# A gated attention and adapter kernel: larger input transfers, layer norms and sums in another place, A's first high part by a casting transfer

## Chip, cores and metric

The kernel runs on the 8 cores of one Trainium2 chip, each with 4 of the 32 batches. The time is the device time of the slowest core in microseconds; in each core TensorE (PE), VectorE (DVE), ScalarE (ACT), GpSimd (POOL) and SyncE (SP, transfers only) run their own queues and meet at semaphores.

## What is computed

x is 32 batches of 64 channels by 512, ctx 32 batches of 64 by 128.

```python
x = x + tanh(g_xattn) * attention(layernorm(x), ctx)     # over the 512
x = x + tanh(g_ffn)   * adapters(layernorm(x))

# attention: q = Wq x, k = Wk ctx, v = Wv ctx (64x64 weights)
energy = einsum('bcn,bcm->bnm', q, k) / sqrt(64)
out    = Wskip x + einsum('bnm,bcm->bcn', softmax(energy), v)

# adapters: 64 of rank 16, 16 chosen for each row
scores = xf @ Wr.T ;  G = softmax over the top 16, zero elsewhere
h      = einsum('nd,krd->nkr', xf, A)
out    = einsum('nkr,kdr->nd', h * G[:, :, None], B) * 2
```

## The kernel before

Each core has 256 rows (4 batches of 64 channels), held as two tiles t = 0, 1 of 128 rows by 512 columns, two batches to a tile. The order on each engine is written out by hand; an engine does its list in order, and a wait holds all that stands behind it.

**First stage.** The halves of x[t], the weights qk and ctx come in six transfers (L235 to L237, L324 to L326), then vs (with the two gates g in its last columns), A's first group in two halves, Wr, the rest of A, and B (L238 to L246). TensorE multiplies Wk and Wq (L804) and that product with ctx (G, L809); ScalarE copies G to SBUF (L397). VectorE takes the statistics of x[t] (L447, L452, L454), GpSimd the power for the reciprocal deviation (L269), VectorE normalises (L458). `energies(t, q)` (L670) makes for one of four column chunks q a 128x256 product with G; `largest` (L462) its two negative maxima, `exps` (L348) two exponentials with their sums, `reciprocals` (L474) and GpSimd's `divide` (L284) the softmax. `turn_prob` (L695) transposes it, `copy_pt` (L480, L355) copies it out of PSUM, `attend` (L707) multiplies with v, on top of the `skip` product (L680). `keep_busy` (L800) are matmuls of constants whose results nobody reads. PSUM has eight banks; ps_e of tile 1's chunks 2 and 3 are those of tile 0's chunks 0 and 2, so their products wait for tile 0 to be read.

**Second stage.** `add_x` adds x, `center` (L505, L362) subtracts the mean, `turn_xf` (L721) transposes, and the product's factors are split in two parts: a high part rounded to the fp32r format (`high_xft` L367, `high_a0` L337, `split_a` L331, `split_b` L342, all ScalarE) and the low rest (L511 on VectorE; `low_a0` L299, `low_a` L290, Wr's L312 and `low_b` L294 on GpSimd; the last two blocks of B, L576, on VectorE). `hidden` (L769, L774, L779) multiplies high by high, high by low and low by high in four groups g, with the router's `score` (L739) and the gates between; `project` (L647 to L649) multiplies with B in eight blocks j and, for its first tile, waits for each block of b_lo (L791).

A layer norm's rstd_f comes from `square` (L375, ScalarE) and `deviation_x1` (L278, L280, GpSimd); the gates need it.

GpSimd's list before: deviation_x(0), divide(0,0), scale_skip, divide(0,1), deviation_x(1), divide(0,2), divide(0,3), low_a0(0), divide(1,0..2), low part of Wr, low_a0(1), low_a(1), deviation_x1(0), deviation_x1(1), low_a(2), low_a(3), low_b(0..5).

Of the kernel before, what the change touches and what calls it, by code (L numbers as in the profile page):

```python
# [13 lines left out]
P = 128  # L14
# [6 lines left out]
def build_program(batches, C, N, M, K, RANK):  # L21

    TILES = batches * C // P
    CHUNKS = N // P
# [13 lines left out]
    ctx_d = dram("ctx", [P, TILES, M])  # L38
    qk_d = dram("qk", [P, 2 * P])
    vs_d = dram("vs", [P, 2 * P + 2])  # L40
# [20 lines left out]
    qk = sb("qk_sb", [P, 2 * P])  # L61
    wq_bd, wk_bd = (qk[:, n * P:(n + 1) * P] for n in range(2))
    vs = sb("vs_sb", [P, 2 * P + 2])
    wv_bd, ws_bd = (vs[:, n * P:(n + 1) * P] for n in range(2))
    g_both = vs[:, 2 * P:2 * P + 2]
# [14 lines left out]
    ctx = sb("ctx_sb", [P, TILES, M])  # L80

# [12 lines left out]
    prob_sum = per_tile("prob_sum", [P, CHUNKS, 2])  # L94
# [67 lines left out]
    x0_in = sems("x0_in", 2)  # L162
    x1_in = sems("x1_in", 2)
    ctx_in = sem("ctx_in")
    qk_in = sem("qk_in")
    vs_in = sem("vs_in")
    wr_in = sem("wr_in")
# [37 lines left out]
    a0_hi_made = sem("a0_hi_made")  # L205
# [25 lines left out]
    with stack, nc.Block() as block:  # L231

        @block.sync
        def _(sp):
            sp.dma_start(qk[:], qk_d).then_inc(qk_in, 16)  # L235
            sp.dma_start(x[0][:, N // 2:N], x_d[0, :, N // 2:N]).then_inc(x0_in[1], 16)
            sp.dma_start(x[1][:, N // 2:N], x_d[1, :, N // 2:N]).then_inc(x1_in[1], 16)  # L237
# [18 lines left out]
        def _(pool):  # L256
# [8 lines left out]
            nc.gpsimd.tensor_tensor(fold[:], ident[:, 0:K], ident[:, K:2 * K], ALU.add).then_inc(constants_made, 1)  # L265

# [41 lines left out]
            low_a0(0)  # L308
            for q in range(CHUNKS - 1):
                divide(1, q)  # L310
# [12 lines left out]
        def _(act):  # L323
            act.dma_start(x[0][:, 0:N // 2], x_d[0, :, 0:N // 2]).then_inc(x0_in[0], 16)  # L324
            act.dma_start(ctx[:], ctx_d).then_inc(ctx_in, 16)
            act.dma_start(x[1][:, 0:N // 2], x_d[1, :, 0:N // 2]).then_inc(x1_in[0], 16)  # L326
# [5 lines left out]

            def high_a0(s):

                chunks = slice(s * HALVES, (s + 1) * HALVES)
                act.wait_ge(a0_in[s], 16)
                nc.scalar.activation(a_hi[:, 0, chunks], a_raw[:, 0, chunks], ACT.Copy).then_inc(a0_hi_made, 1)  # L337
# [53 lines left out]

            act.wait_ge(zeroed, 1)
# [18 lines left out]
            nc.scalar.activation(wr_hl[:, :, 0], wr_raw[:], ACT.Copy).then_inc(wr_hi_made, 1)  # L411
# [28 lines left out]
        def _(dve):  # L440
            nc.vector.memset(g_bd[:], 0.0).then_inc(zeroed, 1)

            def statistics(t):

                for s in range(2):
                    dve.wait_ge((x0_in if t == 0 else x1_in)[s], 16)
# [25 lines left out]
            def reciprocals(t, q):  # L472
                dve.wait_ge(exp_made[t], q + 1)
                nc.vector.reciprocal(prob_rec[t][:, q, :], prob_sum[t][:, q, :]).then_inc(rec_made[t], 1)  # L474
# [169 lines left out]
        def _(pe):  # L644
# [6 lines left out]
            def value(t):  # L651
                if t == 0:
                    pe.wait_ge(vs_in, 16)
                w = nc.tensor.matmul(ps_v[:, t * P:(t + 1) * P], ctx[:, t, :], wv_bd, start=True, stop=True)
# [3 lines left out]
            def energies(t, q):  # L658
# [8 lines left out]
                if (t, q) in ((1, 2), (1, 3)):  # L667

                    pe.wait_ge(exp_made[0], 1 if q == 2 else 3)
# [85 lines left out]
            def hidden(g, n, part, chunks=range(CHUNKS)):  # L755
# [5 lines left out]
                if part == 0:  # L761
                    if first and g == 0:
                        pe.wait_ge(a0_hi_made, 2)
# [39 lines left out]
            pe.wait_ge(qk_in, 16)  # L803
# [3 lines left out]
            pe.wait_ge(ctx_in, 16)  # L807
# [101 lines left out]
```

## Time and profile before

| | |
|---|---|
| Median of 3 runs | 54.56 us (54.14 to 54.63) |
| The profiled run | 54.59 us |
| Span of its slowest core (2) | 52.7 us |
| Spans of the eight cores | 50.3 to 52.7 us |
| Busy on core 2: TensorE, VectorE, ScalarE, GpSimd | 45.3, 26.8, 25.7, 27.4 us |
| Chain that ended last | PE 70%, DVE 9%, DMA 8%, issue 4%, POOL 2% |

The span is from the first to the last instruction of a core; the run's time has 1.9 us around it. Busy shares average over two stages that differ: a first one, to about 25 us, in which engines wait for each other, and a second in which TensorE has no gap. The chain tells which of them sets the end at each moment.

### The profile page before, as it was taken

The page shows a single profiled execution, that of the slowest core. Times are in us where ns is not written, and L with a number is a line of the kernel's source. Part 1 is how long each engine was busy: PE and PEld are TensorE (multiplying, and loading weights), DVE is VectorE, ACT ScalarE, POOL GpSimd, SP SyncE. Part 2 cuts the span into 40 slices and gives each one's busy share as a digit, 9 for nine tenths or more (in the row PEclk, how much of TensorE's full clock was granted, in tenths as well). Part 3 has the DMA queues.
Part 4 walks back from the last instruction along what each step waited for, and adds up shares of the span by engine and source line. Part 5 has one row for each costly group of instructions (what it writes and reads, how often), then busy time and mean ns, then how long its engine had stood idle before and what let it go on. Part 6 is the DMA issues. An engine that isn't in the chain of part 4 may idle for free.

```text
span 52.7 us, 1184 instructions; the slowest of 8 cores (50.3 to 52.7 us)
## 1 busy us (share of the span) xinstructions
PE 45.3 (86%) x341; PEld 40.5 (77%) x341; DVE 26.8 (51%) x85; ACT 25.7 (49%) x72; POOL 27.4 (52%) x35
## 2 busy tenths in 40 slices
PE   1999899708599999994999999999999999999900
PEld 1999698504477845663799999999999999999800
DVE  0303545992435793679803899918998105012030
ACT  0192081999619954784999299525954000000000
POOL 3400040099690489994078999999999600000000
PEclk9999999999755999999999999999999999999999
DMA  0399679999999995100000000000000000410202
GB/s 0 80 293 143 126 196 289 376 331 324 299 324 330 339 324 196 37 3 0 0 0 0 0 12 0 6 0 0 0 0 0 0 0 12 145 54 27 72 0 100
DMA packets 3030, 5.84 MB, mean 111 GB/s; under 512 B 336, under 2 KB 1872, under 8 KB 3024
## 3 DMA queue, kind: packets, MB, share of 16 engines
q1 hardware_dynamic: 2592, 5.38, 33.6%
q10 hardware_dynamic: 432, 0.39, 2.4%
q8 instruction: 3, 0.05, 0.4%
q14 instruction: 3, 0.02, 0.1%
HBM read 5.24 MB, written 0.52 MB: 110 GB/s over the span
## 4 chain that ended last, share of the span: by engine, by line
PE 70%; DVE 9%; DMA 8%; issue 4%; POOL 2%; ACTq 1%; DVEq 0%; POOLq 0%
DMA ctx_sb<-ctx 8%; PE bank L670 8%; PE bank L769 8%; PE bank L779 7%; PE bank L649 7%; PE bank L647 7%; PE bank L648 7%; PE bank L774 7%; PE bank L707 4%; PE bank L695 4%; DVE minus_max L462 2%; PE bank L809 2%; DVE xf L505 2%; PE bank L739 2%; PE bank L680 2%
## 5 line engine op out<-in xcount | busy, mean ns | idle before, releaser
L647 PE MATMUL bank<-b_hi,hgt_hi 128*128 128x256 f32 x32 | 9.0, 281 | 0.0
L648 PE MATMUL bank<-b_lo,hgt_hi 128*128 128x256 f32 x32 | 9.0, 281 | 0.0
L649 PE MATMUL bank<-b_hi,hgt_lo 128*128 128x256 f32 x32 | 9.0, 281 | 0.0
L294 POOL TENSOR_TENSOR b_lo<-b_raw,b_hi 128x512 fp32r<-128x512 f32 x6 | 8.6, 1460 | 0.0
L284 POOL TENSOR_TENSOR prob_n<-prob,prob_rec 128x256 f32<-128x256 f32 x7 | 4.3, 614 | 6.2 <-DVE prob_rec L474 6.2
L290 POOL TENSOR_TENSOR a_lo<-a_raw,a_hi 128x1024 fp32r<-128x1024 f32 x3 | 7.1, 2386 | 0.0
L348 ACT ACTIVATE prob<-bank,minus_max 128x128 f32<-128x128 f32 x16 | 5.7, 370 | 2.8 <-DVE minus_max L462 2.8
L800 PE MATMUL bank<-const-bfloat16-1.0 128*128 128x128 bf16 x57 | 5.8, 279 | 1.1 <-PEq L32 1.1
L670 PE MATMUL bank<-g_bd,xn 128*128 128x256 f32 x16 | 5.6, 511 | 0.9 <-DVE xn L458 0.9
L800 PEld LDWEIGHTS bank<-const-bfloat16-1.0 128*128 128x128 bf16 x57 | 5.3, 132 | 1.2 <-issue 1.1
L648 PEld LDWEIGHTS bank<-b_lo,hgt_hi 128*128 128x128 f32 x32 | 6.0, 189 | 0.0
L649 PEld LDWEIGHTS bank<-b_hi,hgt_lo 128*128 128x128 f32 x32 | 6.0, 189 | 0.0
L647 PEld LDWEIGHTS bank<-b_hi,hgt_hi 128*128 128x128 f32 x32 | 6.0, 189 | 0.0
L581 DVE TENSOR_TENSOR result<-bank,signed_x 128x256 f32<-128x256 f32 x4 | 1.6, 425 | 7.9 <-PE bank L649 7.9
L670 PEld LDWEIGHTS bank<-g_bd,xn 128*128 128x128 f32 x16 | 3.9, 260 | 2.0 <-issue 1.2
L462 DVE TENSOR_REDUCE minus_max<-bank 128x2 f32<-128x256 f32 x8 | 3.4, 425 | 3.0 <-PE bank L670 3.0
L769 PE MATMUL bank<-xft_hi,a_hi 128*128 128x256 f32 x32 | 4.6, 285 | 0.1
L779 PE MATMUL bank<-xft_hi,a_lo 128*128 128x256 f32 x32 | 4.6, 286 | 0.0
L774 PE MATMUL bank<-xft_lo,a_hi 128*128 128x256 f32 x32 | 4.4, 281 | 0.0
L769 PEld LDWEIGHTS bank<-xft_hi,a_hi 128*128 128x128 f32 x32 | 4.1, 188 | 0.3 <-issue 0.3
L774 PEld LDWEIGHTS bank<-xft_lo,a_hi 128*128 128x128 f32 x32 | 4.1, 188 | 0.0
L779 PEld LDWEIGHTS bank<-xft_hi,a_lo 128*128 128x128 f32 x32 | 4.1, 189 | 0.0
(89 smaller groups left out, 79.7 us busy)
## 6 DMA issues: line engine op xcount, KB each, us to landing
b_raw<-b SPq DMA_DIRECT2D x4, 512.0 KB, 12.4
a_raw<-a SPq DMA_DIRECT2D x3, 512.0 KB, 9.9
a_raw<-a SPq DMA_DIRECT2D x2, 256.0 KB, 7.4
out<-result SPq DMA_DIRECT2D x4, 128.0 KB, 1.7
x_sb<-x ACTq DMA_DIRECT2D x2, 128.0 KB, 4.4
x_sb<-x SPq DMA_DIRECT2D x2, 128.0 KB, 4.9
vs_sb<-vs SPq DMA_DIRECT2D x1, 129.0 KB, 6.4
qk_sb<-qk SPq DMA_DIRECT2D x1, 128.0 KB, 2.7
```

Of the source, the lines that this page charges most:

```text
L290: nc.gpsimd.tensor_tensor(a_lo[:, g], a_raw[:, g], a_hi[:, g].bitcast(F32), ALU.subtract).then_inc(a_lo_made, 1)
L294: nc.gpsimd.tensor_tensor(b_lo[:, j], b_raw[:, j], b_hi[:, j].bitcast(F32), ALU.subtract).then_inc(b_lo_made, 1)
L348: w = nc.scalar.activation(prob[t][:, q, b, :], ps_e[t][q][:, b * M:(b + 1) * M], ACT.Exp, bias=minus_max[t][:, q, b:b + 1], accum_out=pro ...
L462: nc.vector.tensor_reduce(minus_max[t][:, q, :], ps_e[t][q][:, 0:2 * M].rearrange("p (b m) -> p b m", m=M), axis=AX_X, op=ALU.max, negate= ...
L647: nc.tensor.matmul(dst, hi_l, hi_r, start=start, stop=False)
L648: nc.tensor.matmul(dst, hi_l, lo_r, start=False, stop=False)
L649: return nc.tensor.matmul(dst, lo_l, hi_r, start=False, stop=stop)
L670: nc.tensor.matmul(ps_e[t][q][:, 0:2 * M], xn[t][:, q * P:(q + 1) * P], g_bd[:, t].rearrange("p b m -> p (b m)"), start=True, stop=True).t ...
L769: nc.tensor.matmul(dst, a_hi[:, g, c, own], xft_hi[:, c], start=n == 0 and c == 0, stop=False)
L774: nc.tensor.matmul(dst, a_hi[:, g, c, own], xft_lo[:, c], start=False, stop=False)
L779: w = nc.tensor.matmul(dst, a_lo[:, g, c, own], xft_hi[:, c], start=False, stop=n == 1 and c == CHUNKS - 1)
L800: nc.tensor.matmul(unused[:, 0:P], ones, ones, start=True, stop=True)
```

## The change

- **Transfers.** qk and ctx become one tensor qkc and one transfer (2 KB rows) on SyncE; each tile of x is one transfer (2 KB rows) on ScalarE's queue; the gates g are a transfer of their own (8-byte rows) behind them; vs loses these two columns.
- **Casting transfer.** GpSimd issues a transfer of A's first group from memory straight into the fp32r tile a_hi, behind its constants. ScalarE's two roundings (`high_a0`) go. A's first group still comes raw as well, for the low part.
- **Sums in PSUM.** The exponentials' sums go to two columns of their energies' bank, and the reciprocals read them there; three waits of TensorE on `exp_made` become waits on `rec_made`, the reciprocal's.
- **Order.** VectorE: statistics(1) ahead of normalize(0), mean(1) behind it, normalize(1) after two maxima. ScalarE: tanh ahead of the copies of G, all eight exponentials in a row, the high part of Wr behind high_xft(0,1), split_a(1) behind high_xft(1,2). GpSimd: both deviations first, then scale_skip, the divisions, low_a0(0). TensorE: eight more fillers, then two energies of tile 1, the skips of tile 0, the other two; attend(0,1) ahead of turn_prob(1,0).

```diff
 @sync
-            sp.dma_start(qk[:], qk_d).then_inc(qk_in, 16)
-            sp.dma_start(x[0][:, N // 2:N], x_d[0, :, N // 2:N]).then_inc(x0_in[1], 16)
-            sp.dma_start(x[1][:, N // 2:N], x_d[1, :, N // 2:N]).then_inc(x1_in[1], 16)
+            sp.dma_start(qkc[:], qkc_d).then_inc(qkc_in, 16)
 @gpsimd
+            pool.dma_start(a_hi[:, 0], a_d[0]).then_inc(a0_hi_in, 16)
...
             def low_a0(s):
-                pool.wait_ge(a0_hi_made, s + 1)
+                pool.wait_ge(a0_in[s], 16)
+                pool.wait_ge(a0_hi_in, 16)
...
             deviation_x(0)
-            divide(0, 0)
-            scale_skip()
-            divide(0, 1)
-            deviation_x(1)
-            divide(0, 2)
-            divide(0, 3)
+            deviation_x(1)
+            scale_skip()
+            for t in range(TILES):
+                for q in range(CHUNKS if t < TILES - 1 else CHUNKS - 1):
+                    divide(t, q)
             low_a0(0)
-            for q in range(CHUNKS - 1):
-                divide(1, q)
             pool.wait_ge(wr_hi_made, 1)
 @scalar
-            act.dma_start(x[0][:, 0:N // 2], x_d[0, :, 0:N // 2]).then_inc(x0_in[0], 16)
-            act.dma_start(ctx[:], ctx_d).then_inc(ctx_in, 16)
-            act.dma_start(x[1][:, 0:N // 2], x_d[1, :, 0:N // 2]).then_inc(x1_in[0], 16)
+            act.dma_start(x[0][:, 0:N], x_d[0]).then_inc(x_in[0], 16)
+            act.dma_start(x[1][:, 0:N], x_d[1]).then_inc(x_in[1], 16)
+            act.dma_start(g_both[:], g_d).then_inc(g_in, 16)
...
-                                             accum_out=prob_sum[t][:, q, b:b + 1])
+                                             accum_out=ps_e[t][q][:, 2 * M + b:2 * M + b + 1])
...
+            act.wait_ge(g_in, 16)
+            nc.scalar.activation(tanh_g[:], g_both[:], ACT.Tanh).then_inc(tanh_made, 1)
             act.wait_ge(zeroed, 1)
...
-            exps(0, 0)
-            exps(0, 1)
-            act.wait_ge(vs_in, 16)
-            nc.scalar.activation(tanh_g[:], g_both, ACT.Tanh).then_inc(tanh_made, 1)
-            exps(0, 2)
-            exps(0, 3)
-            high_a0(0)
-            high_a0(1)
-            split_a(1)
+            for q in range(CHUNKS):
+                exps(0, q)
             for q in range(CHUNKS):
                 exps(1, q)
-            act.wait_ge(wr_in, 16)
-            nc.scalar.activation(wr_hl[:, :, 0], wr_raw[:], ACT.Copy).then_inc(wr_hi_made, 1)
...
             high_xft(0, 0)
+            high_xft(0, 1)
+            act.wait_ge(wr_in, 16)
+            nc.scalar.activation(wr_hl[:, :, 0], wr_raw[:], ACT.Copy).then_inc(wr_hi_made, 1)
             center(1, 2)
-            high_xft(0, 1)
             high_xft(1, 0)
             high_xft(1, 1)
             high_xft(1, 2)
+            split_a(1)
 @vector
             statistics(0)
             mean(0)
+            statistics(1)
             normalize(0, slice(0, P))
             normalize(0, slice(P, N))
+            mean(1)
             largest(0, 0)
             largest(0, 1)
+            normalize(1)
             largest(0, 2)
+            reciprocals(0, 0)
             largest(0, 3)
-            reciprocals(0, 0)
-            statistics(1)
-            reciprocals(0, 1)
-            mean(1)
...
+            reciprocals(0, 1)
+            largest(1, 0)
             reciprocals(0, 2)
-            normalize(1)
+            largest(1, 1)
             reciprocals(0, 3)
-            largest(1, 0)
-            largest(1, 1)
+            copy_pt(0, 0, 0)
+            copy_pt(0, 1, 1)
             largest(1, 2)
             reciprocals(1, 0)
             largest(1, 3)
-            copy_pt(0, 0, 0)
             reciprocals(1, 1)
-            copy_pt(0, 1, 1)
+            copy_pt(0, 2, 3)
             reciprocals(1, 2)
-            copy_pt(0, 2, 3)
             reciprocals(1, 3)
 @tensor
                 if (t, s) == (1, 0):
-                    pe.wait_ge(exp_made[1], 1)
+                    pe.wait_ge(rec_made[1], 1)
...
             value(0)
             value(1)
+            keep_busy(8, bank[7])
+            for q in range(2):
+                energies(1, q)
             skip(0, 0)
             skip(0, 1)
-            for q in range(CHUNKS):
+            for q in range(2, CHUNKS):
                 energies(1, q)
...
             attend(0, 0)
+            attend(0, 1)
             turn_prob(1, 0)
-            attend(0, 1)
```

## Rows read from the trace of the kernel before

**Rows 1.** The table of cores: span, then mean granted TensorE clock of each core.

```profile
core 2: 52.7 us, clock 0.968
...
core 5: 52.6 us, clock 1.000
```

**Rows 2.** The timeline of TensorE, core 2: start us, us, engine, line, operation, tiles [idle before].

```profile
7.75 1.97 PE L670 MATMUL bank<-g_bd,xn 128*128 128x256 f32 x8
...
11.83 1.10 PE L680 MATMUL bank<-xn,skip_w 128*128 128x256 f32 x4 [1.67 <-POOL skip_w L274]
13.81 3.61 PE L670 MATMUL bank<-g_bd,xn 128*128 128x256 f32 x8 [0.88 <-DVE xn L458]
17.26 0.60 PE L695 MATMUL bank<-ident,prob_n 128*128 128x128 f32 x4
17.70 0.60 PE L680 MATMUL bank<-xn,skip_w 128*128 128x256 f32 x2
...
25.33 1.25 PE L769 MATMUL bank<-xft_hi,a_hi 128*128 128x256 f32 x8
```

**Rows 3.** The timeline of TensorE, first of core 0, then of core 5.

```profile
13.98 1.97 PE L670 MATMUL bank<-g_bd,xn 128*128 128x256 f32 x8 [0.87 <-DVE xn L458]
...
8.59 2.51 PE L670 MATMUL bank<-g_bd,xn 128*128 128x256 f32 x8
```

**Rows 4.** Busy time by window, core 2: window, us, engines, PE clock, DMA share, GB/s.

```profile
14.00:16.50 2.50, 2.50 (x6) 1.97 (x7) 0.85 (x2) 0.85 (x6) 1.72 (x2) 0.50 0.99 320
```

**Rows 5.** The landings of x (us from issue), and windows as in Rows 4.

```profile
DMA to landing us min/median/max: 2.9/4.9/6.0
...
2.50:4.00 1.50, 1.50 (x17) 1.50 (x15) 0.00 (x0) 1.46 (x2) 0.00 (x0) 1.00 1.05 285
4.00:8.00 4.00, 3.75 (x32) 3.37 (x30) 1.85 (x6) 1.37 (x5) 0.55 (x1) 1.00 0.81 161
8.00:10.00 2.00, 2.00 (x12) 1.73 (x11) 1.45 (x4) 0.95 (x5) 0.00 (x0) 1.00 0.94 321
```

**Rows 6.** Timelines of VectorE and ScalarE; last line L505: count, ns min/median/max.

```profile
10.24 0.73 DVE L447 BATCH_NORM_STATS2 stats<-x_sb 128x6 f32<-128x256 f32 x2
...
12.91 0.76 DVE L458 TENSOR_SCALAR xn<-x_sb,mean_var,rstd 128x512 f32<-128x512 f32 x1 [0.99 <-POOL rstd L269]
...
17.53 0.42 DVE L462 TENSOR_REDUCE minus_max<-bank 128x2 f32<-128x256 f32 x1 [0.22 <-PE bank L670]
...
18.05 0.42 DVE L480 COPY prob_t<-bank 128x256 f32<-128x256 f32 x1
...
32.81 1.37 DVE L576 TENSOR_TENSOR b_lo<-b_raw,b_hi 128x1024 fp32r<-128x1024 f32 x1
...
6.76 1.14 ACT L397 ACTIVATE g_bd<-bank 64x128 f32<-64x128 f32 x4 [1.59 <-PE bank L809]
...
L505 DVE TENSOR_SCALAR xf<-signed_x,minus_x_sum x2: 274/652/1029, 23.3 to 24.3; 128x128 f32<-128x128 f32 x2
```

**Rows 7.** The timeline of GpSimd, core 2.

```profile
6.61 0.55 POOL L269 TENSOR_TENSOR rstd<-mean_var,minus_half 128x1 f32<-128x1 f32 x1 [4.31 <-DVE mean_var L454]
...
19.83 0.91 POOL L312 TENSOR_TENSOR wr_hl<-wr_raw,wr_hl 128x256 fp32r<-128x256 f32 x1
20.70 1.27 POOL L299 TENSOR_TENSOR a_lo<-a_raw,a_hi 128x512 fp32r<-128x512 f32 x1
21.93 2.35 POOL L290 TENSOR_TENSOR a_lo<-a_raw,a_hi 128x1024 fp32r<-128x1024 f32 x1
26.50 0.23 POOL L278 TENSOR_SCALAR variance<-square_sum 128x1 f32<-128x1 f32 x1 [2.21 <-ACT squares L375]
...
33.06 8.55 POOL L294 TENSOR_TENSOR b_lo<-b_raw,b_hi 128x512 fp32r<-128x512 f32 x6
```

**Rows 8.** The chain of waits, core 2: start us, us, what.

```profile
7.07 0.82 PE bank L800 x14
...
42.16 0.12 PE bank L647
```

More of the change, by code:

```diff
@@ L37, in build_program @@
     x_d = dram("x", [TILES, P, N])
-    ctx_d = dram("ctx", [P, TILES, M])
-    qk_d = dram("qk", [P, 2 * P])
-    vs_d = dram("vs", [P, 2 * P + 2])
+    qkc_d = dram("qkc", [P, 2 * P + TILES * M])
+    vs_d = dram("vs", [P, 2 * P])
+    g_d = dram("g", [P, 2])
     wr_d = dram("wr", [P, CHUNKS, K])
@@ L58, in sems @@
         return [sem(f"{name}{n}") for n in range(count)]
-    qk = sb("qk_sb", [P, 2 * P])
-    wq_bd, wk_bd = (qk[:, n * P:(n + 1) * P] for n in range(2))
-    vs = sb("vs_sb", [P, 2 * P + 2])
+    qkc = sb("qkc_sb", [P, 2 * P + TILES * M])
+    wq_bd, wk_bd = (qkc[:, n * P:(n + 1) * P] for n in range(2))
+    ctx = [qkc[:, 2 * P + t * M:2 * P + (t + 1) * M] for t in range(TILES)]
+    vs = sb("vs_sb", [P, 2 * P])
     wv_bd, ws_bd = (vs[:, n * P:(n + 1) * P] for n in range(2))
-    g_both = vs[:, 2 * P:2 * P + 2]
+    g_both = sb("g_sb", [P, 2])
     wr_raw = sb("wr_raw", [P, CHUNKS, K])
@@ L77, in build_program @@
     qk_bd = sb("qk_bd", [P, P])
-    ctx = sb("ctx_sb", [P, TILES, M])
     x = per_tile("x_sb", [P, N + 1])
@@ L159, in build_program @@
     gate = [bank[5][:, K:2 * K], bank[6][:, K:2 * K]]
[L162 to L165, printed above, removed]
+    x_in = sems("x_in")
+    qkc_in = sem("qkc_in")
     vs_in = sem("vs_in")
+    g_in = sem("g_in")
     wr_in = sem("wr_in")
@@ L204, in build_program @@
     wr_hi_made = sem("wr_hi_made")
-    a0_hi_made = sem("a0_hi_made")
+    a0_hi_in = sem("a0_hi_in")
     a_hi_made = sem("a_hi_made")
@@ L445, in statistics @@
                 for s in range(2):
-                    dve.wait_ge((x0_in if t == 0 else x1_in)[s], 16)
+                    if s == 0:
+                        dve.wait_ge(x_in[t], 16)
                     nc.vector.bn_stats(stats[t][:, s, :], x[t][:, s * N // 2:(s + 1) * N // 2]).then_inc(ln1_step[t], 1)
@@ L473, in reciprocals @@
                 dve.wait_ge(exp_made[t], q + 1)
-                nc.vector.reciprocal(prob_rec[t][:, q, :], prob_sum[t][:, q, :]).then_inc(rec_made[t], 1)
+                nc.vector.reciprocal(prob_rec[t][:, q, :], ps_e[t][q][:, 2 * M:2 * M + 2]).then_inc(rec_made[t], 1)
             def copy_pt(t, first, last):
@@ L653, in value @@
                     pe.wait_ge(vs_in, 16)
-                w = nc.tensor.matmul(ps_v[:, t * P:(t + 1) * P], ctx[:, t, :], wv_bd, start=True, stop=True)
+                w = nc.tensor.matmul(ps_v[:, t * P:(t + 1) * P], ctx[t], wv_bd, start=True, stop=True)
                 if t == TILES - 1:
@@ L667, in energies @@
                 if (t, q) in ((1, 2), (1, 3)):
[L669 removed]
+                    pe.wait_ge(rec_made[0], 1 if q == 2 else 3)
                 nc.tensor.matmul(ps_e[t][q][:, 0:2 * M], xn[t][:, q * P:(q + 1) * P],
@@ L762, in hidden @@
                     if first and g == 0:
-                        pe.wait_ge(a0_hi_made, 2)
+                        pe.wait_ge(a0_hi_in, 16)
                     elif first:
@@ L802, in _ @@
             keep_busy(28, bank[7])
-            pe.wait_ge(qk_in, 16)
+            pe.wait_ge(qkc_in, 16)
             nc.tensor.matmul(ps_m[:, 0:P], wk_bd, wq_bd, start=True, stop=True).then_inc(m_made, 1)
@@ L806, in _ @@
             pe.wait_ge(qk_made, 1)
-            pe.wait_ge(ctx_in, 16)
             for t in range(TILES):
-                nc.tensor.matmul(ps_g[t][:, 0:M], qk_bd[:], ctx[:, t, :], start=True, stop=True).then_inc(g_made[t], 1)
+                nc.tensor.matmul(ps_g[t][:, 0:M], qk_bd[:], ctx[t], start=True, stop=True).then_inc(g_made[t], 1)
             keep_busy(14, bank[7])
@@ L887 @@
     tiles, chunks, groups = batches * C // P, D // P, K * RANK // (2 * P)
[L890 to L893 removed]
+    vs = np.ascontiguousarray(np.concatenate([block_diagonal(Wv.T), block_diagonal(Ws.T)], axis=1))
+    g = np.ascontiguousarray(np.concatenate(
+        [np.broadcast_to(g_xattn.reshape(1, 1), (P, 1)), np.broadcast_to(g_ffn.reshape(1, 1), (P, 1))], axis=1))
     wr = np.ascontiguousarray(Wr.reshape(K, chunks, P).transpose(2, 1, 0))
@@ L902 @@
             "x": np.ascontiguousarray(x[own].reshape(tiles, P, N)),
-            "ctx": np.ascontiguousarray(ctx[own].reshape(tiles, P, M).transpose(1, 0, 2)),
-            "qk": qk, "vs": vs, "wr": wr, "a": a, "b": b,
+            "qkc": np.ascontiguousarray(np.concatenate(
+                [block_diagonal(Wq), block_diagonal(Wk)] + list(ctx[own].reshape(tiles, P, M)), axis=1)),
+            "vs": vs, "g": g, "wr": wr, "a": a, "b": b,
         })
```

11 lines of the change are left out of this document (1 added, 10 removed).

## The prediction, made before the changed kernel ran

> **What bounds the kernel now.** First the table of cores: the profiled core 2 spans 52.7 us at a mean clock of 0.968, core 5 52.6 us at 1.000 [rows 1]. Then the chain of waits, from the end back: from 24.5 us on it is one unbroken run of matmuls; before that it changes engine at every step. So I cut the span at T = 25.33, where the first hidden product (L769) starts [rows 2]. From T to the end of the span is 52.7 - 25.33 = 27.4 us of dense TensorE [rows 1, 2]. Everything ahead of T is latency: loads, first layer norm, energies of tile 0 (E0 = 7.75), energies of tile 1 (E1 = 13.81), softmax, turned probabilities, attention. E1 is 6.1 us behind E0 because tile 1's statistics stand on VectorE only at 10.24, behind tile 0's maxima, and GpSimd's power and the normalisation (12.91) follow [rows 2, 6]. On core 2 the granted clock was 0.50 (of 2.4 GHz, so 1.2) from 14.0 to 16.5, after TensorE had stood still twice for 1.67 and 0.88 us; the eight energies took 3.61 us there and 1.97 on core 0 [rows 2 to 4]: 1.64 us that core 2 lost.
>
> Last the GpSimd rows, the ones that carry this forecast: it fills b_lo back to back from 33.06 to 41.61, and the product that reads the sixth block starts at 42.16 [rows 7, 8]. GpSimd is 0.55 us from stopping TensorE.
>
> **The sum.** On core 2's marks, without a loss of clock.
>
> Loads. x arrives in one 256 KB transfer per tile, qk and ctx in one. Now the halves of x take 2.9 to 6.0 us from issue: the first lands at 1.06 + 2.9 = 4.0, the last at 1.98 + 6.0 = 8.0 [rows 5]. Some 0.50 MB had moved by 4.0 us (0.07 MB ahead of 2.5, then 1.5 us at 285 GB/s), about what x0 and qkc need; I take both at 4.6 (between 4.0 and the 5.7 of today's second halves). Tile 1's x is now second on ScalarE's queue: own 0.26 MB, as much of SyncE's behind qkc, less the little already moved, 0.55 MB from 4.0. At the 161 GB/s of 4 to 8 us (1 KB packets) that is 7.4, at the 321 GB/s of 8 to 10 us (2 and 4 KB) it is 5.7 [rows 5]. GpSimd's transfer adds 0.52 MB to the same stretch, so I stay near the slow end: 7.3, with bounds 5.7 and 9.4 (the third queue, below).
>
> E0. VectorE's queue now has statistics(1) ahead of normalize(0). So x1's landing, which held nobody, holds tile 0: 7.3 + two statistics 0.7 + the first normalisation 0.35 + 0.15 for the hops = **8.5**, against 7.75 [rows 2, 6]. The 8-byte rows of g are a second new wait: behind x1 on the same queue, and ScalarE's tanh stands ahead of the copies of G. g at 7.5 + tanh 0.2 + half of the copies' 1.14 + 0.1 = 8.4 [rows 6]; equal, and queued behind it are all of ScalarE's copies and exponentials. The merged qkc costs nothing: G's copies begin at 6.76 today, and E0 moves to 8.5. Cost: 0.75 us.
>
> E0 to the first turned probabilities. Both tiles are normalised early, so TensorE runs on: eight energies at 0.45, the values 0.45 (half the columns, twice), eight fillers 0.5 (14 take 0.82 now), two skips 0.9, together 5.4 us, 13.9 instead of 17.26 [rows 2, 8]. Here lies the gain: with E0 the same it would be 4.1 us, of which 1.64 is core 2's clock.
>
> Then VectorE is late next. Two copies of turned probabilities (0.42 each), the maxima of (1,2) (0.43) and a reciprocal (0.15) stand ahead of the skip product, which waits for rec(1,0) instead of the exponential: with 0.7 for the turning and its hop, 13.9 + 2.1 = 16.0, against 17.70 [rows 2, 6]. Reciprocals read PSUM and ScalarE adds its sums there; no row shows either. A reciprocal (0.15) could cost up to the 0.42 of a 256-column copy out of PSUM, or nothing more; one reciprocal and no sum lies on the path, so 0 to +0.3, and as two columns are nearer to today's form than 256, taken as 0 [rows 6]. A sum that is quicker or slower moves only ScalarE's exponentials, which have slack behind the maxima.
>
> From that skip to T it is 7.63 us of TensorE's queue now [rows 2]. One center takes 1029 ns against 274 for its twin: it starts at 23.34, while GpSimd's 2.35 us subtraction of A runs to 24.28 [rows 6, 7]. That subtraction moves behind T, so 0.75 comes back. ScalarE has the high part of the router's weights (0.41) ahead of center(1,2), some 0.4 to 0.5 lost. T = 16.0 + 7.4 = **23.4**, 1.9 us earlier.
>
> GpSimd behind T. Its low part of Wr (0.91) now waits for ScalarE's copy behind high_xft(0,1), about T - 1.0; then low_a0(1) 1.27; split_a(1), moved behind the three high copies of tile 1, (1.04) ends at T + 1.4; low_a(1) 2.35 to T + 3.8 [rows 7]. Before, these were done at T - 1.05, and the variances began at 26.50 = T + 1.17. They start 2.65 us later, and from there to the end of b_lo GpSimd has no gap: 41.61 - 26.50 = 15.1 us, the hold of the first block while VectorE makes its own b_lo (32.81 to 34.18) included: six blocks take 8.55, and five of them 1.25 each; that hold comes again, as VectorE's subtraction will meet low_a(3) [rows 6, 7]. The sixth block is done at T + 3.8 + 15.1 = T + 18.9, with its hop T + 19.0, and TensorE wants it at 42.16 = T + 16.83 [rows 8]. **TensorE stops 2.2 us in all** at blocks 2 to 5, each block being 0.71 us of products and 1.25 us of GpSimd. Bounds: 1.7, if 0.5 of Wr's wait goes, to 2.7.
>
> The rest. ScalarE's two copies of A's first group (1.18) go, from a stretch with 1.6 us of idle behind: nothing. The casting transfer: no row shows an issue by GpSimd; between nothing and all of GpSimd's 4.31 us of idle before 6.61 it is hidden, and beyond that each us is one on the first norm; 0.4 as on SyncE is nearest [rows 5, 7]. Its data are wanted near 18 us, and the other 512 KB transfers took 9.9. rstd_f comes later, yet gates stay ready before the turning of gates by some 0.4 us.
>
> Core 2: 23.4 + 27.4 + 2.2 = 53.0. The slowest of eight: core 5, at full mean clock, has E0 at 8.59, 0.84 above core 2 [rows 1, 3]; I add half, 53.3 to 53.4 (neither core 2 nor core 5 need be last again). The profiled run took 54.59 for 52.7, so 1.89 lies around the span, and 54.59 is within 0.03 of the median 54.56. **Forecast 55.2**, 1.2% slower: what the early norms give is spent by late loads and the low parts of B.
>
> **Rivals.**
> Early loads (the other side, 0.20). If the 2 KB packets keep 285 GB/s through the trough of 4 to 8 us (161), x1 lands at 5.9, and all moves 1.4 us: 53.8. It turns the sign from x1 below 6.7. For: the trough has the 1 KB packets, and it ends where they end. Against: GpSimd's half megabyte falls into it [rows 5].
> No stop in B (0.08). If GpSimd's chain were hidden, 2.2 us less: 53.0. For it only a GpSimd faster than its rows; against it, a margin of 0.55 now.
> The third queue (0.15). If GpSimd's 4 KB rows take a third of what moves from 4 us on, x1 needs 0.83 MB, of which 0.64 has moved by 8.0 and the rest at 321 GB/s by 8.6: 56.5; with half, 1.1 MB, 9.4: 57.3. For: 0.52 MB in the same microseconds. Against: it is issued third, at 2.3, and no row shows a third queue.
> The Trainium skill (DMA: Bandwidth & Descriptors, Queues, rings and completion order) states that each DMA engine goes round the queues it has work for, packet by packet. By that rule this rival is the case as soon as GpSimd's descriptors are there; that two queues share is all that the trace shows.
> The clock (0.17). TensorE waits 1.4 us at 14.5, and then 0.5 us in each of four blocks of B. If the slowest core falls to half clock as core 2 did, 1.6 us more: 56.8 [rows 3, 4].
> That A's high part is not what the products need would move no time.
>
> **The numbers.** The forecast has 0.40, its own range 54.6 to 55.9 (x1 6.9 to 7.9, the stop 1.7 to 2.7). Within 1% of the median (54.0 to 55.1) is what this kernel's runs can't tell from no change. Faster: no stop 0.07 and early loads 0.13, 0.20. Same: the rest of early loads 0.07 and half of the forecast's 0.40, 0.27. Slower: the other half, third queue 0.15, clock 0.17 and what is left, 0.53. The range 53.6 to 56.9 leaves out the case without a stop and the worst of the third queue.
>
> **What would show it.** Tile 0's normalisation directly behind tile 1's second statistics, near 8.1; ScalarE idle until g lands; energies of tile 1 from 11.2; T near 23.4; center(1,0) at 0.27; GpSimd's first b_lo ending at T + 12.7 and the last at T + 18.9; TensorE waiting for GpSimd b_lo about 2 us in the first output products. Wrong is the forecast if that wait is missing, or if x1 is not the last thing before E0.

## The result, and the profile after

The changed kernel takes 59.94 us (median of 4 runs, 59.29 to 60.97) against 54.56. A chip runs some executions in a slower state, and the ratios with an interval in this document compare fast ones alone, so they differ from the quotients of the medians: here 1.085 times the kernel before, 95% interval 1.073 to 1.096. I had forecast 55.2, with 56.9 as the upper end. The profiled run took 59.29 us with a span of 57.5 on core 3, so 1.79 us lies around the span; its numbers are set against mine on that core. The table of cores (core, span, mean granted TensorE clock), to be read against [rows 1]:

```profile
core 3: 57.5 us, clock 0.941
core 4: 56.1 us, clock 0.970
core 5: 55.9 us, clock 1.000
```

Every core is slow, not one: core 5, whose energies came at full speed (1.97 us), is 3.3 us above the 52.6 it had [rows 1]. So most of the loss is no matter of the clock. The timeline of TensorE (start, duration, engine, line, operation, tiles, count, idle before and what ended it), core 3, answers to [rows 2]:

```profile
6.39 0.46 PE L789 MATMUL bank<-qkc_sb 128*128 128x128 f32 x2 [2.16 <-DMA qkc_sb<-qkc]
...
10.93 3.75 PE L655 MATMUL bank<-g_bd,xn 128*128 128x256 f32 x8 [1.28 <-ACT g_bd L387]
...
17.26 1.03 PE L655 MATMUL bank<-g_bd,xn 128*128 128x256 f32 x4
18.12 0.60 PE L680 MATMUL bank<-ident,prob_n 128*128 128x128 f32 x4
20.14 0.67 PE L665 MATMUL bank<-xn,skip_w 128*128 128x256 f32 x2 [1.42 <-DVE prob_rec L459]
...
27.34 0.41 PE L706 MATMUL bank<-ident,xf 128*128 128x128 f32 x2 [0.30 <-ACT xf L350]
27.68 1.40 PE L754 MATMUL bank<-xft_hi,a_hi 128*128 128x256 f32 x8
```

E0, the start of tile 0's energies, stands at 10.93 instead of 7.75, and T at 27.68 instead of 25.33 [rows 2]. Behind E0 the early norms do what they should: tile 1's last energies end at 18.3, with no wait for a normalisation in between. On core 5 the same rows run from E0 = 11.09 through the skip at 18.46 to T = 26.01.

What E0 waited for stands in the timeline of ScalarE, core 3, and in the chain of waits (start, duration, what):

```profile
9.98 0.20 ACT L381 ACTIVATE tanh_g<-g_sb 128x2 f32<-128x2 f32 x1 [2.74 <-DMA g_sb<-g]
10.12 1.13 ACT L387 ACTIVATE g_bd<-bank 64x128 f32<-64x128 f32 x4
```

```profile
1.97 7.92 DMA g_sb<-g
9.93 0.04 issue
9.98 0.04 ACT tanh_g L381
```

The two numbers of g, 128 rows of 8 bytes, take 7.92 us from issue. ScalarE's copies of G stand behind its tanh, and the energies behind them. E0 is 1.07 us after g's landing in all eight cores (g lands 6.6 to 8.1 us after its issue at 1.97, E0 is 9.65 to 11.16). x of tile 1 had landed before (VectorE's timeline, core 3):

```profile
6.54 0.75 DVE L432 BATCH_NORM_STATS2 stats<-x_sb 128x6 f32<-128x256 f32 x2 [4.82 <-DMA x_sb<-x]
...
8.80 0.75 DVE L432 BATCH_NORM_STATS2 stats<-x_sb 128x6 f32<-128x256 f32 x2 [1.14 <-DMA x_sb<-x]
9.47 0.72 DVE L443 TENSOR_SCALAR xn<-x_sb,mean_var,rstd 128x128 f32<-128x128 f32 x2
...
22.29 0.87 DVE L454 TENSOR_TENSOR prob_n<-prob,prob_rec 128x256 f32<-128x256 f32 x1
...
26.11 0.48 DVE L490 TENSOR_SCALAR xf<-signed_x,minus_x_sum 128x128 f32<-128x128 f32 x2
```

The clock adds to it. Busy time by window of core 3 (window, us, then PE, PEld, DVE, ACT, POOL, granted clock, DMA share, GB/s), against [rows 4, 5]:

```profile
4.00:8.00 4.00, 1.79 (x18) 1.36 (x16) 1.01 (x4) 0.28 (x1) 0.19 (x1) 0.98 0.91 187
...
8.00:14.50 6.50, 5.22 (x24) 4.26 (x23) 3.44 (x11) 2.77 (x14) 1.53 (x3) 0.50 1.03 322
```

The granted clock was 0.50 (1.2 of 2.4 GHz) from 8.0 to 14.5: the eight energies took 3.75 us, 1.97 on core 5. By this column it fell in five of eight cores: in core 3 at 8.0, after the 2.16 us wait for qkc; in cores 1, 2 and 4 between 10.5 and 11.0 and in core 6 at 11.9, after TensorE had stood for the copies of G (2.68 us on core 1). In a sixth, core 0, the energies took 2.55 us at a printed 1.00; the last section comes back to that.

GpSimd, core 3, against [rows 7], and TensorE's waits from 36 us on (waiting line, what it waited for: us in total, times, longest):

```profile
2.45 0.79 POOL L261 DMA_DIRECT2D a_hi<-a  x1 [0.17 <-issue]
...
26.94 0.73 POOL L306 TENSOR_TENSOR wr_hl<-wr_raw,wr_hl 128x256 fp32r<-128x256 f32 x1 [2.66 <-ACT wr_hl L401]
...
31.68 0.23 POOL L274 TENSOR_SCALAR variance<-square_sum 128x1 f32<-128x1 f32 x1
...
38.22 8.51 POOL L290 TENSOR_TENSOR b_lo<-b_raw,b_hi 128x512 fp32r<-128x512 f32 x6
```

```profile
PE bank L632 <- POOL b_lo L290: 0.9, 3, 0.3
PE bank L632 <- DVE hgt_lo L555: 0.6, 1, 0.6
```

The variances start at T + 4.0 and b_lo ends at 46.73 = T + 19.05. The product that reads the sixth block starts at 46.87, T + 19.2, where it was T + 16.83 [rows 8]. Of these 2.4 us, 0.9 lie ahead of the first output product (T + 14.0, before T + 13.1): it waits for VectorE's hgt_lo, and VectorE is late because its own block of b_lo took 2.83 us beside GpSimd's subtraction of A (1.37 before [rows 6]). The other 1.5 come at the three waits for b_lo. From T to the end of the span it is 29.8 to 29.9 us in every core, against 27.4 before.

### The profile page after: what moved, and what is told of

Its sections match the earlier page's. It is cut to its first block, busy times and chain, and to the rows that moved or that the text cites. A ratio compares the mean times of both kernels' runs of the same rounds, so it can differ in the third digit from the quotient of the medians.

```text
span 57.5 us, 1194 instructions; the slowest of 8 cores (55.9 to 57.5 us)
## 1 busy us (share of the span) xinstructions
PE 46.6 (81%) x349; PEld 41.4 (72%) x349; DVE 27.2 (47%) x85; ACT 24.4 (42%) x70; POOL 28.3 (49%) x36
## 4 chain that ended last, share of the span: by engine, by line
PE 37%; POOL 15%; DMA 14%; issue 11%; ACT 11%; POOLq 3%; DVE 2%; ACTq 2%; DVEq 0%
DMA g_sb<-g 14%; POOL b_lo L290 11%; PE bank L655 10%; ACT b_hi L330 5%; PE bank L632 5%; PE bank L634 5%; PE bank L633 5%; PE bank L692 4%; PE bank L665 3%; POOLq L228 3%; PE bank L680 3%; POOL rstd_f L276 2%; ACT a_hi L325 2%; PE bank L706 1%; ACT prob_t L343 1%
## 5 line engine op out<-in xcount | busy, mean ns | idle before, releaser
L785 PE MATMUL bank<-const-bfloat16-1.0 128*128 128x128 bf16 x65 | 6.7, 280 | 1.1 <-PEq L32 1.1
L785 PEld LDWEIGHTS bank<-const-bfloat16-1.0 128*128 128x128 bf16 x65 | 6.0, 130 | 1.2 <-issue 1.1
L265 POOL TENSOR_TENSOR rstd<-mean_var,minus_half 128x1 f32<-128x1 f32 x2 | 1.1, 555 | 6.9 <-DVE mean_var L439 6.9
L432 DVE BATCH_NORM_STATS2 stats<-x_sb 128x6 f32<-128x256 f32 x4 | 1.5, 418 | 6.0 <-DMA x_sb<-x 6.0
```

The source lines that it names most:

```text
L785: nc.tensor.matmul(unused[:, 0:P], ones, ones, start=True, stop=True)
```

## The experiments

All times are medians; the kernel before, run beside each set on the same chip, gave 54.54, 54.55, 54.57 and 54.47 us. "Rest" is the span minus T. Landings are counted from issue and are minima and maxima over the cores.

**e1, the wait for g.** The tanh and its wait go from ahead of ScalarE's copies of G to where the kernel before had them.

```diff
-            act.wait_ge(g_in, 16)
-            nc.scalar.activation(tanh_g[:], g_both[:], ACT.Tanh).then_inc(tanh_made, 1)
             act.wait_ge(zeroed, 1)
...
+            exps(0, 0)
+            exps(0, 1)
+            act.wait_ge(g_in, 16)
+            nc.scalar.activation(tanh_g[:], g_both[:], ACT.Tanh).then_inc(tanh_made, 1)
+            exps(0, 2)
+            exps(0, 3)
```

> The changed kernel with one wait moved: ScalarE's tanh of the gates (and its wait for g) stands behind the second exponential of tile 0, as in the kernel before, and no longer ahead of the copies of G. No transfer is changed. Theory 'wait for g': tile 0's first energies (E0) start 1.07 us behind g's landing in all eight cores of the changed kernel, so they should now follow x1's landing by 1.3 us: 8.3 us in the cores where x1 landed at 7.0, about 10.3 where it landed at 8.9, and the time falls by 1 to 2.5 us, to 57.5 to 59. Rival 'all loads are late' (the casting transfer and larger transfers hold x and qkc back): E0 moves by less than 0.5 us and the time stays at 59.5 to 60.

57.80 us, ratio to before 1.051 (1.032 to 1.070). E0 now follows the landing of tile 1's x by 1.2 to 1.4 us in every core, as expected, and stands between 8.49 and 10.40 (9.65 to 11.16 with the wait for g). TensorE's timeline of its core 3:

```profile
8.70 1.96 PE L657 MATMUL bank<-g_bd,xn 128*128 128x256 f32 x8 [1.59 <-DVE xn L445]
```

Same wait place, other releaser: VectorE's xn, 2.2 us sooner than in the changed kernel's core 3 (whose loads were among the late ones, and this core's among the early), and in 1.96 us. The eight energies take longer than 1.97 us in two cores of eight instead of six. The rest is 29.8 to 30.0 still. So g with the clock it costs is about 2.1 us of the 5.4.

**e2, the third queue against the large transfers.** The casting transfer is issued behind GpSimd's second power instead of at 2.45.

> The changed kernel with GpSimd's casting transfer issued behind its second power (about 10.5 us) instead of at 2.4 us, so that it shares no microsecond with x, qkc and g. Theory 'third queue': x1 lands at least 1 us earlier than its 5.5 to 7.7 us from issue and g with it, and the time falls by 1.5 us or more. Theory 'wait for g': g's landing is late by its own 8-byte rows behind x1; it stays 1.5 to 2 us behind x1 and E0 moves by less than 0.7 us, the time stays over 59. Either way the first products must not wait for A's high part, which has 10 us left.

60.69 us. x of tile 1 takes 5.4 to 7.5 us, g 7.3 to 8.7: no sooner than with the casting transfer early. The rival that GpSimd's half megabyte makes x1 late falls for the 256 KB transfers.

**e3, the stop behind GpSimd, first try.** ScalarE makes the high parts of Wr and of A's second group directly behind the exponentials.

> The changed kernel with ScalarE's high part of Wr and split_a(1) back directly behind the exponentials, so that GpSimd can make the low parts of Wr and A while tile 1's probabilities are turned. Theory 'low parts': the stops of TensorE in the first output products (2.2 us, in each of the eight cores) go, GpSimd's subtraction of A again holds VectorE's center of tile 1 (1.0 us instead of 0.27), which gives 0.6 to 0.8 back: 1.4 to 1.7 us faster than the changed kernel, 58.3. Rival: the stop is not what sets the end, then less than 0.5 us faster.

60.44 us, where 58.3 was expected. TensorE's waits for b_lo are gone and the rest is 28.1 to 28.7, but T is 2 us later: nothing gained. The timelines of VectorE and GpSimd, core 1:

```profile
23.68 2.69 DVE L490 TENSOR_SCALAR xf<-signed_x,minus_x_sum 128x128 f32<-128x128 f32 x2
```

```profile
23.75 2.34 POOL L286 TENSOR_TENSOR a_lo<-a_raw,a_hi 128x1024 fp32r<-128x1024 f32 x1
```

Two centers that take 0.48 us in the changed kernel take 2.69 while GpSimd's subtraction runs: the first ends within 0.1 us of it, at 26.2, and the second takes its usual 0.28. So it is in all eight cores (the longer center takes 2.37 to 2.50). The prediction read this hold off the 1029 ns of one center [rows 6]; here it is at full size. This agrees with the Trainium skill (SBUF — State Buffer, Terms), by which the loser of the pair that VectorE and GpSimd share blocks for the other's whole instruction; the measured loss is 2.69 - 0.48 = 2.2 us beside an instruction of 2.34.

**e4, g first on its queue.**

> The changed kernel with the small transfer g (128 rows of 8 bytes) first on ScalarE's queue, ahead of x0 and x1. If g was late by its place (third, behind 512 KB), it lands by 4 us, x0 and x1 about 0.5 us later than in the changed kernel, E0 follows x1 by 1.3 us, and the time falls by 1 to 2 us. If 128 small rows are slow in themselves, g takes over 5 us from issue even here, and x0 is held back by over 1 us: no gain or a loss.

61.0 us, ratio 1.110 (1.093 to 1.127). g now lands after 2.9 to 3.3 us, but the two x transfers behind it after 3.8 to 6.4 and 7.5 to 8.2. They are also issued 0.5 us later, and so x1 is there 1 to 2.5 us later in absolute time (9.5 to 10.2 instead of 7.0 to 9.2), and E0 is at 10.75 to 11.43. The small rows don't only come late themselves; x1, the second transfer behind them on the queue, comes late too.

**e5, g as two columns of qkc.**

> The changed kernel with the gates g as two more columns of the qkc transfer and no transfer of their own; tanh keeps its place ahead of the copies of G. Theory 'wait for g': the wait is gone with the transfer; E0 follows x1's landing by 1.3 us as with the moved tanh, 57 to 58 us. Theory 'small rows are costly': with g first, x1 landed 1 to 2.5 us later; without the 128 small rows x1 should land no later than its 5.2 to 7.9 us from issue, and if their cost is felt from behind too, some 0.5 us earlier.

58.45 us, ratio 1.063 (1.048 to 1.078). qkc lands after 3.4 to 6.1 us, x1 after 5.3 to 8.1, and E0 is 8.51 to 11.18. That is x1 + 1.2 to 1.3 in six cores. In cores 6 and 3, the slowest one, it is x1 + 1.9 and + 2.2: there nothing but TensorE's own run from qkc on stands ahead of E0, 3.9 us of it. Without g's own transfer x1 is no sooner, so g had not delayed what stood ahead of it.

**e6, the six smaller transfers of before, under e1's order.**

> The changed kernel's orders and casting transfer with the kernel before's transfers: qk, ctx, the halves of x and vs with g as separate 1 KB-row transfers, tanh behind the second exponential. To be compared with the moved tanh alone (57.8). Theory 'larger transfers land late': x1 lands earlier than there (before: last half 5.1 to 6.7 us from issue, that is 7.1 to 8.7), E0 7.8 to 9.5 and 0.5 to 1 us faster. Rival 'the transfers' shape does not matter, only that tile 0 waits for tile 1's x': within 0.5 us of the moved tanh.

60.53 us, 2.7 above e1, where 0.5 to 1 below was expected. x of tile 0 is sooner, but in cores 3, 5 and 6 one half of x1 lands only after 7.5 to 8.4 us and E0 is up to 11.6: with tile 1's statistics ahead of tile 0's normalisation, the last of four halves sets E0.

**e7, tile 1's statistics behind tile 0's normalisation (with e1).**

```diff
             mean(0)
-            statistics(1)
             normalize(0, slice(0, P))
             normalize(0, slice(P, N))
+            statistics(1)
```

> The moved tanh, and tile 1's statistics behind tile 0's normalisation, so that tile 0 waits only for its own x. Theory 'tile 1's x holds tile 0': E0 becomes x0's landing + 2.3 us or the way of qkc through G, 7.0 to 9.0 us instead of 8.5 to 10.4, while tile 1's energies still come 2.7 us behind E0 or a little later; 1 to 1.5 us faster than the moved tanh, about 56.5. Rival: E1 is then late (statistics behind x1 at 7.2 to 9.2, mean, power and normalisation, 2.5 us more) and eats the gain.

58.32 us, ratio 1.063 (1.022 to 1.103), not distinguishable from e1 and not the 1 to 1.5 us below it that were expected. E0 is 7.26 to 7.5 in the cores where x0 lands after 3.6 to 3.8 us, as hoped, but 9.8 to 11.5 where x0 and qkc take 5.3 to 6.6. The slowest core decides, and it is slow because x0 and qkc are.

**e8, the low parts of A placed in GpSimd's gaps (with e1).** low_a0(0) between the two tiles' divisions, the high parts of Wr and A1 behind the exponentials, and low_a(1) only once VectorE's centers are done (which e3 lacked):

```diff
             low_a0(1)
+            pool.wait_ge(xf_made[1], 2)
             low_a(1)
```

> The moved tanh, and GpSimd's low parts placed in its gaps: low_a0(0) between the divisions of the tiles, ScalarE's high parts of Wr and of A's second group behind the exponentials, the low part of Wr and low_a0(1) right after the divisions, and low_a(1) only when VectorE has both centers. Theory 'low parts and port': low_a(1) ends near T + 1.3 instead of T + 4.0, so the stops in the first output products go (2.2 us), and VectorE's center is not held (it took 2.4 us too long where low_a(1) met it): 2.2 us faster than the moved tanh, 55.6. Rival: the router's or the gates' way becomes the stop, less than 1 us faster.

55.67 us, ratio 1.016 (0.999 to 1.033): 2.1 us below e1, as expected. The rest is 27.6 to 27.7, TensorE waits for no b_lo, and no center is held. So the stop is worth 2.1 us and comes from the order of GpSimd and ScalarE alone.

**e11, the larger transfers alone, in the kernel before.** x per tile and qkc in one transfer, g alone behind x, everything else as before, ScalarE's two roundings too.

> The kernel before with the changed transfers alone: qkc and each tile of x in one transfer, g in its own 8-byte rows, waited for where the kernel before waited for vs; no casting transfer, no order changed. Theory 'the larger transfers land later for tile 0': x0 whole at 4.8 to 7.4 against 5.1 to 5.9 for its later half now, and in half of the cores x0 and qkc are 1 us or more later: 55.0 to 56.0, slower than the kernel before by 0.5 to 1.5. Rival 'larger transfers are neutral or a gain, the order did the harm': 54.0 to 54.6.

56.57 us, ratio 1.033 (1.025 to 1.041). x0 lands after 3.5 to 5.9 us, qkc after 3.3 to 5.6; E0 is 7.11 to 10.58, before it was 6.79 to 8.59. The larger transfers by themselves (g's own with them) cost 2.0 us. Four cores get them early (3.3 to 3.9 us) and four late (4.7 to 5.9).

The landing is not all of E0's lateness. Once qkc is there, TensorE runs two products of the weights, four with ctx and 22 fillers (`keep_busy`) ahead of E0. The 14 fillers that come last, on core 5 and then on core 4:

```profile
5.98 0.98 PE L798 MATMUL bank<-const-bfloat16-1.0 128*128 128x128 bf16 x14
8.90 1.70 PE L798 MATMUL bank<-const-bfloat16-1.0 128*128 128x128 bf16 x14
```

From the first of these products to E0 it is 2.5 to 2.6 us in cores 0, 1 and 5, where the fillers take 0.98, and 3.6 to 3.9 in the other five, where they take 1.4 to 1.7. So of the 3.3 us between E0 on core 5 (7.11) and on core 4 (10.39) 2.0 are qkc's landing and 1.2 slower products. Core 5 of [rows 3] is such a core: in the kernel before its qk had landed by 4.7, its 14 fillers took 1.70 us and its E0 was 8.59.

**e12, e8 with e7's order.**

> As e9_split_best with the changed kernel's larger transfers and g in its own transfer. Tile 0 follows x0 (+2.3) or qkc instead of x1: against the same without the statistics moved (55.7) up to 1 us faster in cores where x0 lands early, nothing in those where qkc lands at 7 us and G is then the last; 55.0 to 55.7. The difference to e9_split_best is the transfers alone: 1.5 us or more by the theory that a 256 KB transfer's landing is that of its slowest part, less than 0.5 if the transfers' shape does not matter.

55.3 us, ratio 1.016 (1.007 to 1.025). The best median with the large transfers; the late cores have E0 at 9.7 to 10.3, the early ones at 6.9 to 7.5.

**e9, the same with the small transfers.**

> All repairs together with the kernel before's transfers (1 KB rows, gates in vs): tanh behind the second exponential, tile 1's statistics behind tile 0's normalisation, GpSimd's low parts in its gaps, the casting transfer early. Theory 'tile 0 must wait only for its own halves': E0 6.8 to 8.6 as in the kernel before, T = E0 + 14.9, 27.65 from T to the end, so spans of 49.4 to 51.2 and 52.5 to 53.5 us, faster than the kernel before. Rival 'tile 1 then waits': where a half of tile 1's x lands at 10 us or later (three cores did with these transfers), E1 waits, TensorE falls to half clock, and the time is 55 or more.

55.37 us (54.19 to 57.31), level with e12, where 1.5 us or more between the two was expected: with the casting transfer in both, the shape of the loads makes no difference. E0 is 6.54 to 9.07, but halves of x1 land after up to 8.4 us, and in four cores (0, 1, 5, 7) tile 1's energies wait for one until 11.4 to 13.1. In core 3 TensorE waits 1.07 us for vs instead, and in core 6 tile 0 itself is late.

**e10, e9 with the casting transfer late.**

> As e9_split_best, with the casting transfer issued behind GpSimd's second power. With the 1 KB transfers three cores had a half of tile 1's x land at 9.5 to 10.4, against 6.7 to 8.7 in the kernel before, and the third queue is the only thing of the transfers that differed. Theory 'third queue delays the last of many small transfers': those late landings go, and this is 0.5 us or more faster than e9_split_best. Rival (as with the larger transfers): no change within 0.5 us.

59.08 us, ratio 1.082 (1.072 to 1.091), for a reason of its own. GpSimd's timeline, core 3:

```profile
9.70 0.82 POOL L301 DMA_DIRECT2D a_hi<-a  x1
...
20.00 1.26 POOL L297 TENSOR_TENSOR a_lo<-a_raw,a_hi 128x512 fp32r<-128x512 f32 x1 [5.96 <-DMA a_hi<-a]
```

The casting transfer needs 8.9 to 10.2 us here too, and with it issued at 9.70 GpSimd waits 5.96 us for its data. Yet the halves of x land after 6.8 us at the latest, 8.4 in e9. That pointed back to the third queue, for small transfers; the last four runs bear on it.

**e13, e9 without the casting transfer.** ScalarE rounds A's first group in the wait between tile 1's second and third exponentials.

```diff
-            pool.dma_start(a_hi[:, 0], a_d[0]).then_inc(a0_hi_in, 16)
...
-            for q in range(CHUNKS):
-                exps(1, q)
+            exps(1, 0)
+            exps(1, 1)
+            high_a0(0)
+            high_a0(1)
+            exps(1, 2)
+            exps(1, 3)
```

> e9_split_best (55.37 us) without the casting transfer: ScalarE rounds A's first group itself again, in the 1.9 us in which it waits between tile 1's second and third exponentials. If the third queue makes the last halves of x late (e9: 4.3 to 8.4 us after their issue; before: 5.1 to 6.7), they land 4 to 6.8 us after their issue, tile 1's first energies start by 11.9 in every core, the spans are 49.5 to 51.7 and the median is 53.2 to 54.3: faster than the kernel before. If the order of the work and not the queue leaves x late, the halves still take up to 8.4 us and the time stays at 55.0 to 55.7.

53.49 us (53.14 to 53.78, 6 runs), against 54.47 (53.17 to 55.3, 11 runs) for the kernel before: a median 1.8% lower, without an interval. Ten of those eleven are above all six; the eleventh, 53.17, lies among them. So it is the usual run that gains, and not the best one: in each of the eleven, one to seven cores have a mean clock of 0.968 or less, in the six none is below 0.993. The halves of x land after at most 6.0 us, tile 1's energies start between 10.0 and 12.2, and every core is close to full clock:

```profile
core 2: 50.8 us, clock 0.993
core 3: 51.8 us, clock 0.996
core 4: 50.5 us, clock 1.000
```

So with the small transfers the casting transfer costs 1.9 us between the medians (55.37 to 53.49; the kernel before moved by 0.1 between the two sets). The five runs of e9 spread over 3 us, and from the lowest of them it is 0.7. The early norms do pay once it is gone. Whether it costs as a third queue, by its half megabyte or by casting, no run separates. One core (3) has tile 1's first energies at 12.23, past my 11.9, since its energies of tile 0 took 2.77 us.

**e14, the casting transfer alone, in the kernel before.**

> The kernel before, with one thing of the change: GpSimd starts the casting transfer and ScalarE does not round A's first group. If the third queue delays the last small transfers by 1.5 to 2 us, halves of x of tile 1 land up to 8.4 us after their issue instead of 6.7; they are needed only about 3 us after tile 0's, so 0 to 1 us of it shows: 54.6 to 55.8. If the queue delays nothing, ScalarE's 1.1 us saved lies beside VectorE's maxima and the time is 54.2 to 54.8.

54.75 us (54.39 to 55.14, 6 runs) against 54.47: 0.3 us, within what these runs can tell. The landings do move: the last half of x lands after up to 8.7 us in some core, 6.7 before. And so does a transfer that I hadn't looked at. The timeline of ScalarE, core 3, in e14 and then in the kernel before, with full clock in both:

```profile
14.81 1.06 ACT L333 ACTIVATE a_hi<-a_raw 128x1024 fp32r<-128x1024 f32 x1 [3.08 <-DMA a_raw<-a]
15.78 0.35 ACT L344 ACTIVATE prob<-bank,minus_max 128x128 f32<-128x128 f32 x1
```

```profile
12.92 1.06 ACT L331 ACTIVATE a_hi<-a_raw 128x1024 fp32r<-128x1024 f32 x1 [0.36 <-DMA a_raw<-a]
```

A's second group lands 1.9 us later, and its rounding stands ahead of tile 1's exponentials on ScalarE: T is 24.64 there instead of 23.46. That is the casting transfer's price in the kernel before, 1.2 us on such a core; little of it shows in the median, since there the slowest cores were ones with a fallen clock, and T is 25.79 at most in e14 against 25.35.

**e15, is VectorE held by a late half?** e13 with tile 1's statistics behind tile 0's first maximum.

> e13_no_cast with tile 1's statistics and mean moved behind the first of tile 0's maxima on VectorE. If x of tile 1 arrives in time after the casting transfer is gone, this changes nothing beyond 0.3 us. If a late half of x still holds VectorE, tile 0's exponentials start up to 1 us earlier in the late cores, but their divisions are not what tile 1 waits for, so at most 0.5 us of it shows.

54.36 us (52.82 to 54.88): no gain, and the lowest of its runs is the lowest of the study. In the other runs I can't say what the order did. The profiled one has core 5 at 52.9 us and a clock of 0.968, where one half of x took 6.9 us.

**e16, the changed kernel without the casting transfer.**

> The changed kernel without the casting transfer, ScalarE rounding A's first group between tile 1's second and third exponentials; everything else as changed. The wait for g stays, and g's rows stand behind 512 KB on ScalarE's queue either way: if that alone makes g late, it still lands 6.6 to 8.1 us after its issue and the median is 59.0 to 60.2. If the third queue has a part in it, g lands 0.5 to 1.5 us sooner and the median falls by as much, to 58 to 59.

60.11 us (59.45 to 61.88, 6 runs), as with it. g lands after 6.3 to 8.6 us. The casting transfer has no part in the result of the change: there, g is what E0 waits for, and it is late on its own.

The terms, side by side:

| what | runs | us |
|---|---|---|
| wait for g, with the clock it costs | e1 against the change | 2.1 |
| GpSimd's stop of TensorE | e8 against e1 | 2.1 |
| larger transfers alone, with g's own | e11 against before | 2.0 |
| casting transfer, beside the large transfers, the small ones, and in the kernel before | e16; e13 against e9; e14 | 0, 1.9, 0.3 |

They are not a sum: the early norms give some of it back. Taken back one after the other, the wait for g and the stop leave 55.67 us (e8) against 54.55, and the last 1.1 us are of the loads and the orders together.

## Why the prediction was wrong

Right was what stands on TensorE and GpSimd, once E0 is given. From E0 to T I had 14.9 us (8.5 to 23.4), and core 5 took 14.92. The stop came where I put it: b_lo done at T + 19.05 (T + 18.9 forecast), variances T + 4.0 (T + 3.8), rest 29.8 (29.6). Center(1,0) and its twin took 0.48 together, which is the 0.75 us given back that I counted. Center(1,2) behind the router's weights cost 0.30, not 0.4 to 0.5; divide_last took 0.87 beside GpSimd's own work, where I had no term; VectorE's 1.26 us of idle behind it hid that. Reciprocals out of PSUM took 0.16, the 0.15 that I assumed.

**The step that failed is "g at 7.5".** I wrote that g, behind x1 on the same queue, would land 0.2 us after x1's 7.3, and so gave it no cost ("equal"). That took a tiny transfer as free behind a large one. In cores 1, 2, 4 and 6 x1 did land at 7.0 to 7.3, as forecast, and g came 1.4 to 2.7 us behind it, in the others 0.8 to 1.5. E0 was 10.93 on core 3 instead of 8.5: 2.4 us. x1 has the larger part in them: it landed at 8.7 there and not at 7.3, which is 1.4 us, and g came 1.2 us behind it instead of 0.2, which is 1.0. In the four late cores x1 came at 8.6 to 9.2, outside my own range of 6.9 to 7.9. e1 shows that E0 waits for g, and e4 that the 128 rows of 8 bytes delay x1 also. I had named the right risk, all of ScalarE's copies queued behind it, and didn't bound its size from both sides as I had done for x1.

**Second, the landings of x0 and qkc.** I took both at 4.6 and said that they cost nothing (G's copies begin at 6.76). They land between 4.6 and 6.8 us from the start; half of the cores are late, and a run's time is that of the slowest. On core 3 qkc ended a wait of 2.16 us at 6.39. One value where the row's own spread was 2.9 to 6.0 [rows 5] hid this; the slowest of eight draws is what counts, and my 0.3 us for it was too little. e11 measures it: 2.0 us without any other part of the change but g's own transfer. Part of that is TensorE's slower products ahead of E0 (e11). Core 5 of [rows 3] had shown both, at a full mean clock, and I had allowed half of its 0.84 us without asking what it was.

**The clock rival (0.17) came true in its size and not in its place.** I had put the fall at TensorE's 1.4 us wait ahead of the skip. That wait came, 1.42 us at 18.7, and the clock stayed at 1.00 behind it; it was at 0.50 from 8.0 to 14.5, over tile 0's energies, which I had not priced. That the cost, 1.83 us from E0 to T against core 5, is near my 1.6 is luck. Nor is a long wait for a load the whole of it: cores 5 and 7 waited 2.17 and 2.44 us for qkc and had their energies at full speed. On core 3 E0 to T was 1.85 us above my 14.9. 1.78 of these are the eight energies. With 2.4 for E0 and 0.2 for the rest this makes 4.5, the whole distance from my 53.0 to 57.5.

The third queue (0.15, 56.5 to 57.3, x1 at 8.6 to 9.4) would fit where x1 landed in the late cores, but it is not the reason: e2 and e16 show no effect beside the large transfers. What I wrote of it holds for 1 KB rows (e9 against e13, and e14), and there it makes A's second group late as well. Of the Trainium skill's statement (DMA: Bandwidth & Descriptors, Queues, rings and completion order) that engines go round their queues packet by packet, these last runs agree as far as the small transfers were later beside a third queue; why those of 2 KB rows were not, no row here explains.

Why some of the cores get the 256 KB transfers x0 and qkc after 3 to 4 us and some after 4.6 to 6.6 stays open. In both shapes it is other cores in each run, so it is not a matter of the core.

## What to carry to other kernels

Cost each transfer by its own landing in the slowest of all cores, a tiny one above all: keep scalars in the tail columns of a tensor that is loaded anyway, and put their first reader behind the critical work of its queue, not ahead of it. When a step is moved, list what each in-order engine does next until it meets the bound engine again; that worked here to 0.15 us, both for the stop it predicted and for the order (e8) that removes it. Undoing the parts one by one found a kernel whose median is below both (e13): early norms pay with small loads, a late reader of g, e8's order of the low parts, and no casting transfer.

## What the runs showed of the hardware

- 128 rows of 8 bytes at the end of a queue landed 0.8 to 2.7 us after the transfer ahead of them, and up to 3.8 in e7. Ahead of two 256 KB transfers they landed after 2.9 to 3.3 us, and the second of the two was there 1 to 2.5 us later, 0.5 of it by its later issue (e4).
- A 512 KB casting transfer from GpSimd held its engine for 0.79 to 0.83 us at issue, and landed 8.3 to 11.1 us later over all runs: 8.3 to 11.1 where it was issued at 2.5, 8.8 to 10.2 at 9.3 to 11.6 (e2, e10).
- The granted clock that the profile prints doesn't show all that TensorE loses in its first microseconds. Two 128-column products took 0.77 us on core 5 of the changed kernel, at a printed 1.00, and 0.46 on core 3:

```profile
6.41 0.77 PE L789 MATMUL bank<-qkc_sb 128*128 128x128 f32 x2 [2.17 <-DMA qkc_sb<-qkc]
```

In e16 the eight energies took 3.75 us on core 6, whose mean clock is given as 1.000: as long as on the changed kernel's core 3 at 0.50. Whether this is the clock, recorded too late, is not shown. To compare cores in this stage, go by the duration of products of the same shape.
